# A routed feed-forward kernel: weight copies on ScalarE for three tiles, a later count, fewer warming products, tokens laid out as 4p+t

## The diff under test

ScalarE copies `w1_now` for tiles 0, 1 and 2, under a semaphore of its own; VectorE copies from tile 3 on. VectorE counts for the second table behind the second tile's rows, directly ahead of the table, instead of ahead of the first tile. The second six of the twelve warming products go, with the wait for the earlier scatters between the two sixes. Partition p of tile t of a batch holds token 4p+t instead of 128t+p, so that the reads of `x` and `pairs` and the stores of `out` take runs of neighbouring rows on each partition; the row numbers in `dest` follow.

```diff
+    NA = 3
...
-            xv = x.rearrange("b (t p) d -> b p t d", p=P)
+            xv = x.rearrange("b (p t) d -> b p t d", p=P)
...
-            pv = pairs.rearrange("(t p c) d -> p t (c d)", p=P, c=2)
+            pv = pairs.rearrange("(b p t c) d -> b p t (c d)", b=B, p=P, c=2)
             for k, (a, z) in enumerate(CHUNKS):
-                sp.dma_start(pair_sb[:, a:z, :], pv[:, a:z, :]).then_inc(pair_in[k], 16)
-            ov = out.rearrange("b (t p) d -> p (b t) d", p=P)
+                b, t = divmod(a, TT)
+                sp.dma_start(pair_sb[:, a:z, :], pv[b, :, t:t + z - a, :]).then_inc(pair_in[k], 16)
+            ov = out.rearrange("b (p t) d -> b p t d", p=P)
             for k, (a, z) in enumerate(CHUNKS):
+                b, t = divmod(a, TT)
                 sp.wait_ge(out_ready, k + 1)
-                sp.dma_start(ov[:, a:z, :], out_sb[:, a:z, :]).then_inc(stored, 16)
+                sp.dma_start(ov[b, :, t:t + z - a, :], out_sb[:, a:z, :]).then_inc(stored, 16)
...
-            pool.iota(dest[:, :], [[2 * P, NT], [1, 2]], base=0, channel_multiplier=2).then_inc(consts, 1)
+            pool.iota(dest[:, :], [[2 * S, B], [1, 2 * TT]], base=0, channel_multiplier=2 * TT).then_inc(consts, 1)
...
+            def first_w1(j, par):
+
+                e = act.value_load(tab_w[0:1, j:j + 1], min_val=0, max_val=(E - 1) * F)
+                if j >= 2:
+                    act.wait_ge(h_full, j - 1)
+                act.copy(w1_now[:, par, :], w1_sb[:, bass.ds(e, F)]).then_inc(w1_early, 1)
+
+            act.wait_ge(ld_ffn, 32)
+            act.wait_ge(tab_ready, 1)
+            for j in range(2):
+                first_w1(j, j)
             for u in range(R):
                 gelu(u, u)
+                if u < NA - 2:
+                    first_w1(u + 2, u % 2)
...
             keep_warm(ps_s[:, 3, :], 6)
-            for t in range(TT):
-                pe.wait_ge(sent[t], 32 * (B - 1))
-            keep_warm(ps_s[:, 3, :], 6)
...
-                pe.wait_ge(w1_ready, j + 1)
+                if isinstance(j, int) and j < NA:
+                    pe.wait_ge(w1_early, j + 1)
+                else:
+                    pe.wait_ge(w1_ready, j + 1 - NA)
...
             place(NR - 1)
-            rest_counts()
...
-                if not isinstance(j, int) or j >= 2:
-                    dve.wait_ge(h_full, j - 1)
+                dve.wait_ge(h_full, j - 1)
...
+                if NA <= j < NJ:
+                    take_w1(j, j % 2)
                 if j < NJ:
-                    take_w1(j, j % 2)
                     take_rows(j, j % 2)
                 if j == 1:
+                    rest_counts()
                     tile_table(slice(NE, NJ), 0, gap[:, :], ahead[:, 0:1])
```

More of the change, by code:

```diff
@@ L232, in build @@
         h_full, h_used = sem("h_full"), sem("h_used")
-        w1_ready = sem("w1_ready")
+        w1_ready, w1_early = sem("w1_ready"), sem("w1_early")
         y_full, y_used = sem("y_full"), sem("y_used")
```

## What the kernel has to compute

```python
# x (4, 512, 128), context (4, 77, 128), 16 heads, 8 experts of width 512, top 2 of 9 routes
x = x + cross_attention(layernorm(x), ctx, mask)
n = layernorm(x)
probs = softmax(n @ router_w + router_b)          # 9 routes: 8 experts and the identity
top_v, top_i = top_k(probs, 2)
h = gelu(einsum('btd,edf->ebtf', n, w1))
y = einsum('ebtf,efd->ebtd', h, w2)
out = x + sum over the two routes of gate * (y of that expert, or n for the identity)
```

## Where the time went without the edit

| what | before |
|---|---|
| time, median of 3 runs | 231.11 us (230.93 to 231.69) |
| the profiled execution's own time / its span | 231.04 us / 229.1 us |
| mean granted TensorE clock | 0.934 |
| busy share: PE, DVE, ACT, POOL | 83%, 68%, 44%, 45% |
| chain that ended last, by engine | PE 55%, DVE 26%, ACT 6%, DMA 5% |
| count for the second table on DVE | from 129.76 to 131.24 us |
| first two `w1_now` copies on DVE, start | 132.28 and 134.87 us |
| landing of an `xg` load, median | 2.0 us |
| GpSimd's last scatter into the slots, issued | 135.15 us |
| loads for the sixth tile on, first issue | 138.69 us |
| steady loop, 156.5 to 212 us | PE busy 55.50 of 55.50 us |

### One profiled run, no edit

The page is one execution under the profiler, slowest core; times in us unless marked ns, Lnnn a source line. Parts: engine busy times, 40 slices in busy tenths (PEclk is TensorE's granted clock), DMA queues, the critical chain, the costliest instruction groups (busy, mean ns, idle before and its releaser), DMA issues.

```text
span 229.1 us, 5292 instructions
## 1 busy us (share of the span) xinstructions
PE 190.9 (83%) x1499; PEld 162.4 (71%) x1500; DVE 154.7 (68%) x522; ACT 101.6 (44%) x211; POOL 102.3 (45%) x147
## 2 busy tenths in 40 slices
PE   7897598979998999999783597999999999999200
PEld 2454587858877887778772266889999999999200
DVE  3699849797889788988968755644555455454145
ACT  2522645757866786568674222223323323323000
POOL 7269201000206760576067762887445545555400
PEclk9999679999999999999997589999999999999855
DMA  3607699999920100010011231122222222210098
GB/s 102 186 0 310 225 322 353 294 375 379 373 74 32 43 10 3 19 50 13 1 33 43 75 82 48 48 60 70 66 76 54 69 64 69 58 49 4 3 292 257
DMA packets 23589, 26.83 MB, mean 117 GB/s; under 512 B 3591, under 2 KB 15936, under 8 KB 23567
## 3 DMA queue, kind: packets, MB, share of 16 engines
q1 hardware_dynamic: 20719, 22.70, 31.4%
q0 software_dynamic: 2272, 3.75, 5.2%
q10 hardware_dynamic: 576, 0.11, 0.2%
HBM read 10.54 MB, written 16.95 MB: 120 GB/s over the span
## 4 chain that ended last, share of the span: by engine, by line
PE 55%; DVE 26%; ACT 6%; DMA 5%; issue 4%; DVEq 1%; SPq 1%; POOL 1%; POOLq 0%
PE ps_s L948 14%; PE ps_av L824 11%; PE ps_av L957 7%; PE ps_o L957 7%; PE ps_t L815 5%; DVE sc L1088 5%; DVE mx L1084 4%; DMA pair_sb<-pairs 3%; PE ps_s L730 2%; ACT ex L673 2%; ACT xn_sb L578 2%; DMA ctx_sb<-in_ctx 2%; PE ps_t L939 2%; PE ps_s L791 2%; PE ps_t L759 1%
## 5 line engine op out<-in xcount | busy, mean ns | idle before, releaser
L528 POOL DMA_INDIRECT pairs<-yg,xg x39 | 38.3, 981 | 34.9 <-DVE yg L1273 27.1
L709 ACT ACTIVATE hT<-ps_s 128x512 f32<-128x512 f32 x39 | 23.3, 598 | 58.7 <-PE ps_s L948 55.4
L486 POOL DMA_INDIRECT slots<-rows,slot x32 | 31.6, 987 | 32.8 <-issue 32.8
L948 PE MATMUL ps_s<-xgT,w_now 128*128 128x128 f32 x312 | 42.0, 278 | 2.4 <-DVE xgT L1259 2.4
L824 PE MATMUL ps_av<-vbd,exT 128*128 128x99 f32 x320 | 40.9, 283 | 0.0
L824 PEld LDWEIGHTS ps_av<-vbd,exT 128*128 128x128 f32 x320 | 39.7, 201 | 1.4 <-issue 1.4
L948 PEld LDWEIGHTS ps_s<-xgT,w_now 128*128 128x128 f32 x312 | 37.9, 192 | 3.8 <-DVE xgT L1259 3.6
L1266 DVE COPY w_now<-w_sb 128x512 f32 x39 | 18.4, 472 | 19.8 <-issue 15.3
L815 PE MATMUL ps_t<-ident,ex 128*128 128x128 f32 x160 | 24.2, 283 | 4.5 <-ACT exT L560 3.7
L1084 DVE TENSOR_REDUCE mx<-ps_s 128x8 f32<-128x616 f32 x32 | 25.3, 790 | 2.9 <-PE ps_s L791 2.9
L1088 DVE TENSOR_TENSOR sc<-ps_s,mx 128x616 f32<-128x616 f32 x32 | 25.6, 800 | 1.1
(11 more groups left out here) (173 smaller groups left out, 249.7 us busy)
## 6 DMA issues: line engine op xcount, KB each, us to landing
slots<-padrows SPq DMA_DIRECT2D x24, 260.0 KB, 5.4
slots<-padrows SPq DMA_DIRECT2D x8, 325.0 KB, 7.1
xg<-slots SPq DMA_DIRECT2D x39, 65.0 KB, 1.8
pairs<-zeros SPq DMA_DIRECT2D x4, 512.0 KB, 4.6
w_sb<-in_L_ffn_w SPq DMA_DIRECT2D x1, 2048.0 KB, 9.7
pair_sb<-pairs SPq DMA_DIRECT2D x3, 512.0 KB, 4.8
x_sb<-in_x SPq DMA_DIRECT2D x4, 256.0 KB, 6.5
out<-x_sb SPq DMA_DIRECT2D x3, 256.0 KB, 2.9
```

The costliest lines, as they stand in the source:

```text
L486: pool.indirect_dma_start(slots, bass.IndirectOffsetOnAxis(ap=slot[b][:, t, c:c + 1], axis=0), rows[:, t, :], None, bounds_check=ROWS - 1, ...
L528: pool.indirect_dma_start(pairs, bass.IndirectOffsetOnAxis(ap=xg[:, u, D + 1:D + 2].bitcast(U32), axis=0), yg[:, u % 4, :], None, bounds_c ...
L709: act.activation(hT[:, u % 2, :], ps_h[u % 2], ACT.Gelu).then_inc(h_used, 1)
L948: m = pe.matmul(ps_h[par][:, P * c:P * (c + 1)], w1_now[:, par, P * c:P * (c + 1)], xgT[:, par, :], start=True, stop=True)
```

## Timing with the edit

The kernel now needs 1.3% less time.

The changed kernel took 228.27 us (median of 4 runs, 228.0 to 229.31), against 231.4 us before (4 runs, 230.93 to 231.89): a ratio of 0.9873 with a 95% interval of 0.9833 to 0.9912, so about 2.9 us less by the ratio, and 3.1 by the medians. The profiled execution took 228.0 us with a span of 225.5 us.

A forecast was written before the change was run, and what follows sets the result against it. The prediction took VectorE's program order between the last ranks and the third expert tile to set the time: 231.11 - 2.8 - 1.0 = 227.3 us, taken as 227.5 for a slower first tile, range 225.7 to 229.6.

The forecast's parts named there:

- The chain to the third tile: Last ranks to third expert tile: third product starts near 136.6 instead of 139.40 us, a gain of 2.8 us.
- Most of the lead lasts: Tiles after the third product: TensorE is busy throughout at unchanged cost, so most of the 2.8 us lead should last.
- the sixth tile's load: Later tiles: issue stays near 138.7 us, held by GpSimd's last scatter; lands near 140.7, before TensorE needs it.
- Half a microsecond at the start: Kernel start: context waits behind `x` in a 4.53 us transfer; longer runs of rows were to save 0.5 us.
- Half a microsecond at the end: Kernel end: pairs take 5.74 us; longer runs land the first chunk earlier, the only landing that counts, saving 0.5 us.
- The sum: Whole kernel: 231.11 less 2.8 for the third tile and 1.0 for both ends gives 227.3 us.
- The way to slower: TensorE's first six or so batches: half the warming keeps clock 0.50, about 0.9 us more each, 232.6 us; slower 0.07.

## Looking back

### Why the prediction was right, and where a term missed

**Main cause.** The change gains because VectorE reaches the third tile's rows sooner. The stretch from the last ranks to the third tile's product shrank from 10.97 to 8.36 us. Two parts bring this about, the six warming products fewer and the weight copies on ScalarE, and in the kernels that ran, neither gave it all without the other. With the six warming products and their wait put back into the changed kernel, the stretch was 10.46 us and the kernel took 230.54 us; with VectorE copying the first three tiles' weights again, it was 9.82 us and the kernel took 230.23 us; with the warming products alone cut from the kernel before, it was 9.56 us and the kernel took 230.56 us. The whole change took 228.27 us, and the kernel before, timed beside each of these, 231.05 to 231.46 us. How the gain divides between the two stays open: the kernel with all warming products also counts late, behind the rows. With the count early it would be at about 9.2 us, an estimate from its 10.46 us and the 1.24 us that TensorE waited there ahead of the third product; no run has that kernel.

**The chain to the third tile, forecast at 2.8 us.** Right: it measured 2.61. The forecast let VectorE copy two tiles' rows by 3.7 us after the last ranks; it was 4.0 us, since the second tile's transpose waited for its load, which landed at 130.85 us.

**Most of the lead lasts.** Right: the other tiles took 77.84 us after and 77.73 before. TensorE was not busy throughout as forecast, but it was busy as long as before, 73.08 us after 73.19. The forecast that the sixth tile's load would not hold TensorE held too; with the count put back ahead of the first tile, where the third product came 1.33 us sooner, that load did hold it, for 0.68 us.

**Half a microsecond at the start, from longer runs of `x`.** This is the term that failed. The sum took 0.5 us for a context that arrives sooner behind `x`. `x` itself did arrive sooner: VectorE's first statistics began at 4.01 us, after 4.38 before. But the context's transposes began at 6.37 us in the changed kernel and at 6.26 us with the layout alone, after 5.96 before. Over all eight traces they began at 6.15 to 6.61 us with the new layout and at 5.96 to 6.76 us with the old one, which shows no gain. In the changed kernel they stood behind the opening warming products, which ended at 6.35 us, and their weight load had waited for GpSimd's constants until 6.34; with the layout alone the chain led there through GpSimd's constants. In the trace with all twelve of the later warming products back in place the context was itself the last to come, and landed at 6.33 us, against 5.83 before. By the last ranks nothing of a lead can be assigned to the layout: the three kernels with the old one had them at 128.43 to 129.33 us, the five with the new one at 127.46 to 130.18.

**Half a microsecond at the end.** Right in kind and nearly in size: 0.40 us in the changed kernel, 0.48 with the layout alone. The forecast had only the first chunk's landing count. Of the 0.40, that gave under 0.1 us (from the issue of the read to the first addition 3.81 us before, 3.73 after); the larger part is that the additions for later chunks no longer stood waiting, 5.24 us from the first addition's start to the last's, after 5.52. The reads of 512 KB of pairs came in pieces of 1 KB before and of 4 KB after, yet their median time from issue to landing fell only from 4.8 to 4.5 us. (The rate over the stretch, 263 and 272 GB/s, says no more than its length, as the bytes are the same.) The Trainium skill, page "DMA: Bandwidth & Descriptors", section Specifications, puts the least size for line rate at 512 B. The trace agrees in so far as pieces that were already above that size gained little.

**The sum.** The terms that came true give 2.61 - 0.11 + 0.40 = 2.9 us, and the ratio 0.9873 of 231.4 us gives 2.9. The forecast sum of 3.8 was high by the 0.5 us at the start and by 0.1 to 0.2 us in each of the others. The profiled spans differ by 3.6 us, but 0.70 of that was there at the last ranks and belongs to no part of the change that the runs could find; it goes with the granted clock between 26 and 31 us, 0.66 after and 0.50 before.

**The way to slower, a low clock for six batches of products.** It did not come about in the changed kernel's trace, where the first product took 1.54 us and the third 1.16. In the run with the warming products alone cut, only the first two products were slow, at 2.07 and 1.91 us: the price was 0.9 us in a batch as forecast, but for few batches, and it held the third product by 0.2 us at most (its rows were there at 138.61 us, it started at 138.82). The low clock can come later, too: with the warming products cut and VectorE copying the weights, TensorE waited 1.83 us ahead of the third product, the granted clock was 0.67 in the 3.7 us from that product's start, and the tiles from there on took 78.57 us, 0.73 more than in the changed kernel.

**What the forecast did not see.** It took the later count as part of the shorter chain. With the count put back ahead of the first tile, the stretch to the third tile was 7.03 us instead of 8.36, as VectorE then counts while it would otherwise wait for the first transpose (1.72 us idle in the changed kernel). Only about 0.4 us of this is sure to be the count's, the time that TensorE waited for the third rows in the changed kernel (0.43 us); in the other trace the third tile's load also landed sooner. That kernel took 228.76 us, in runs apart from those of the change, so whether its median is better stays open.

### What to carry to other kernels

Follow the order of the program on the engine that writes the table everyone waits for: what counts is each thing that stands ahead of the table, and taking away one of two (the late start, the copies) gives only a part. A filler that keeps one engine warm costs as much as another engine's next step waits behind it: six warming products fewer in the kernel before brought the first transpose 2.05 us nearer to the last ranks and the third product 1.41 us. Before a step is moved later, look whether it already ran in idle time, where it was free. And when two parts are changed together, test each with the other steps in their old places; here a count that had moved as well kept one part from being measured by itself.

### What the runs showed of the hardware that was not expected

The same opening part ran differently from trace to trace. The twelve opening warming products took 4.07 us in the trace before, 4.84 in the changed kernel and 5.30 with the count put back ahead of the first tile, though this part of the three programs is the same. Between 26 and 31 us the granted clock was 0.66 in the changed kernel and 0.67 in the one with VectorE's copies, and these two have the earliest last ranks of the eight traces, at 127.73 and 127.46 us. The other six had 0.50 there, and their last ranks at 128.43 to 130.18 us, so that the eight lie up to 2.7 us apart. The Trainium skill, page "TensorE: Matmul & The Clock Gate", Part 1, says that the number of products at the low clock varies from run to run. The traces agree, and 2.7 us is nearly as much as the change brought.

A copy of weights by VectorE takes 0.43 us, but three times that beside certain work of GpSimd. The timeline of the changed kernel at the sixth tile:

```profile
141.12 1.04 POOL L502 TENSOR_TENSOR part<-rows,g 128x512 f32<-128x512 f32 x1
141.16 1.28 DVE L1280 COPY w_now<-w_sb 128x512 f32 x1 [0.74 <-PE ps_s L964]
...
142.70 1.16 PE L964 MATMUL ps_s<-xgT,w_now 128*128 128x128 f32 x8 [0.66 <-DVE xgT L1274]
```

The copy ends 0.28 us after GpSimd's multiplication, and TensorE's product for the sixth tile waits for the rows that VectorE copies behind it. The Trainium skill, page "SBUF — State Buffer", section Who interferes with whom, says that a VectorE copy in a two-port mode and a GpSimd instruction keep each other out for a whole instruction. The trace agrees: 1.28 us beside GpSimd, 0.43 us alone.
